# Four reorderings in a fused embedding, scan, attention and expert kernel: the scan's tails behind its mains, a bias on GpSimd, later weight loads, the last expert item in halves

**Trace summary.** One profiled execution on the slowest core, in us unless ns is written; L12 is line 12 of the kernel. 1 busy time (PEld: TensorE's weight loads), 2 busy tenths in 40 slices (PEclk: granted clock), 3 DMA queues, 4 the chain that ended last, 5 costly groups with the idle time before them and its releaser, 6 DMA issues.

```text
span 948.0 us, 13363 instructions
## 1 busy us (share of the span) xinstructions
PE 738.0 (78%) x4941; PEld 626.1 (66%) x4941; DVE 550.7 (58%) x1388; ACT 317.0 (33%) x721; POOL 229.8 (24%) x243
## 2 busy tenths in 40 slices
PE   3177999899898972554288788787956999999993
PEld 3166867576695651112287677676956999999993
DVE  2278999757430049766246565714823777777770
ACT  0022211021233211462155544422311556666650
POOL 3540122111100000002512222430072024444432
PEclk9678977767689995556589889997896999999997
DMA  8700200000100022003800000010045167777742
GB/s 211 181 2 2 101 1 1 1 1 1 50 1 0 1 68 57 1 1 87 239 4 3 3 3 5 4 67 0 2 150 215 47 192 219 226 227 224 219 110 57
DMA packets 36476, 70.70 MB, mean 75 GB/s; under 512 B 6862, under 2 KB 27434, under 8 KB 34076
## 3 DMA queue, kind: packets, MB, share of 16 engines
q0 software_dynamic: 12128, 45.63, 16.4%
q1 hardware_dynamic: 24284, 24.23, 9.2%
HBM read 59.66 MB, written 10.67 MB: 74 GB/s over the span
## 4 chain that ended last, share of the span: by engine, by line
PE 61%; DVE 18%; issue 6%; DMA 4%; another core or an unknown queue 3%; ACT 3%; POOL 2%; SPq 2%; POOLq 0%; ACTq 0%; DVEq 0%
PE bank L1435 7%; PE bank L1156 4%; PE bank L1105 4%; PE bank L1404 3%; PE bank L1407 3%; PE bank L1408 3%; PE bank L1406 3%; PE bank L1405 3%; PE bank L1129 2%; PE bank L1365 2%; PE bank L1166 2%; PE bank L1106 2%; PE bank L1080 1%; PE bank L1276 1%
## 5 line engine op out<-in xcount | busy, mean ns | idle before, releaser
L1940 DVE TENSOR_SCALAR big<-bank 128x256 f32<-128x256 f32 (+1 forms) x126 | 52.2, 414 | 63.5 <-PE bank L1408 42.9
L992 ACT ACTIVATE big<-bank 128x256 f32<-128x256 f32 (+1 forms) x126 | 47.6, 379 | 65.5 <-PE bank L1408 41.8
L1884 DVE TENSOR_REDUCE amx<-bank 128x3 f32<-128x423 f32 (+1 forms) x48 | 26.0, 542 | 69.4 <-PE bank L1276 52.5
L668 POOL TENSOR_TENSOR big<-big,arc 128x423 f32<-128x423 f32 (+1 forms) x48 | 38.1, 816 | 106.5 <-DVE arc L1904 106.5
L701 POOL DMA_INDIRECT total<-big,goal x32 | 53.7, 1679 | 26.0 <-ACT big L982 14.7
L1404 PE MATMUL bank<-x_lead,w_lead 128*128 128x256 f32 x192 | 56.2, 293 | 0.0
L1407 PE MATMUL bank<-x_both,w_lead 128*128 128x256 f32 x192 | 54.5, 284 | 0.0
L1408 PE MATMUL bank<-x_both,w_rest 128*128 128x256 f32 x192 | 54.2, 282 | 0.0
L1406 PE MATMUL bank<-x_lead,w_rest 128*128 128x256 f32 x192 | 54.0, 281 | 0.0
L1405 PE MATMUL bank<-x_rest,w_lead 128*128 128x256 f32 x192 | 53.8, 280 | 0.0
L1105 PE MATMUL bank<-wreg,mreg 128*64 128x141 f32 x192 | 52.3, 361 | 0.0
(11 more groups left out here) (476 smaller groups left out, 2114.9 us busy)
## 6 DMA issues: line engine op xcount, KB each, us to landing
x_slots<-creg SPq DMA_DIRECT2D x2, 1552.0 KB, 17.6
big<-x_slots SPq DMA_DIRECT2D x16, 194.0 KB
big<-in_patches SPq DMA_DIRECT2D x1, 1536.0 KB, 7.7
areg<-in_e_gate_up SPq DMA_DIRECT2D x1, 1536.0 KB, 23.9
shared_lead<-in_e_gate_up POOLq DMA_DIRECT2D x1, 1536.0 KB, 6.8
wreg<-in_ffn_w SPq DMA_DIRECT2D x1, 1152.0 KB
out<-total SPq DMA_DIRECT2D x2, 423.0 KB, 3.9
wreg<-in_in_w SPq DMA_DIRECT2D x2, 419.0 KB
```

The costliest lines, as they stand in the source:

```text
L992: nc.scalar.activation(GS[:, n % 3, 0:w], bank[2 * (n % 2)][:, 0:w], ACT.Silu).then_inc(S["g_silu"], 1)
L1940: v.tensor_scalar(UM[:, n % 3, 0:w], bank[2 * (n % 2) + 1][:, 0:w], 10.0, -10.0, ALU.min, ALU.max).then_inc(S["u_clip"], 1)
```

**Starting point.**

| | us |
|---|---|
| median of 3 runs (946.16 to 948.92) | 946.45 |
| profiled execution, its own time | 949.83 |
| span of the profile | 948.0 |
| TensorE busy (78% of the span) | 738.0 |
| VectorE busy (58%) | 550.7 |
| ScalarE busy (33%) | 317.0 |
| GpSimd busy (24%) | 229.8 |

**Task.**

```python
h = concatenate([tok(x, W, b), txt(x_txt, emb)], axis=1)          # 8 x 141 x 192
h = h + scan_block(layernorm(h))
h = h + quantised_ffn(layernorm(h))
h = h + attention(layernorm(h))
h = h + experts(layernorm(h))

# in scan_block, for each of two directions, 6 heads of 64, state 16:
state = state * dA_t + (dt_t * x_t) * B_t
y_t   = state @ C_t

# attention:
out = softmax(q @ k.T / 8) @ v @ w_o + b_o

# experts: top 2 of 8, weights normalised
gate = minimum(x @ W1, 10); up = clip(x @ W3, -10, 10)
y    = expert_shared(x) + sum_e combine[:, e] * ((silu(gate) * up) @ W2)
```

**Patch.** In the scan the six main matmuls of an iteration come first and the six tail matmuls after them. The attention bias is loaded into all partitions and added to the residual by GpSimd ahead of the softmax's normalisation; the nine bias matmuls go. The weights of routed tiles 1 and 2 (counted from 0) are requested only once the rows of tile 0 have been read. Down products count their semaphore per half of 128 slots; the last item's second half goes to a bank of its own, each half is scaled and added as it comes, and the down product of the item before it moves between the last item's gate and up blocks.

```diff
@@ -259,7 +259,7 @@
         Vt = area(mreg, 4 * HID + TP, [P, 2, HID // 2])
         TAILS = [lead_rest(f"tail_{n}", wreg_at, 4 * NQK + KH * D + m * NB * R, NB * R, F32R) for m, n in enumerate(("lead", "rest", "both"))]
-        abo = sb("abo", [1, D])
+        abo = sb("abo", [P, D])
         QW = 2 * L
@@ -406,6 +406,15 @@
         TOK = lambda kind, c: (SHARED[c] if kind == "shared" else GCH) * P
+        def halves(g):
+            return sum(TOK(*x) // P for x in ITEMS[:g])
+        def result(g, q):
+            o = bank[6] if q and g == len(ITEMS) - 1 else bank[4 + g % 2]
+            return o[:, q * D:(q + 1) * D]
         def emptied(g):
@@ -508,7 +517,7 @@
                 load(v_both[half * DB:(half + 1) * DB, :], i["w_v"][DA:D, :], "ld_att")
             load(awo, i["w_o"].rearrange("(k p) n -> p k n", p=P), "ld_att")
-            load(abo[:, :], i["b_o"], "ld_att")
+            load(abo[:, :], i["b_o"].partition_broadcast(P).rearrange("p a n -> p (a n)"), "ld_att")
@@ -661,6 +670,9 @@
                 pool.tensor_copy(TAILS[m][:, :].rearrange("p (b n) -> p b n", n=R), tails).then_inc(S["att_rest"], 1)
+            pool.wait_ge(ln_x, 3 * TT)
+            pool.tensor_tensor(H[:, :, :], H[:, :, :], abo[:, :].unsqueeze(1).to_broadcast([P, TT, D]), ALU.add)\
+                .then_inc(S["const_ready"], 1)
             for b in range(NB):
@@ -696,8 +708,8 @@
                 else:
                     pool.wait_ge(S["total_in"], 32)
-                pool.wait_ge(S["y_out"], GCH * (j + 1))
                 for q in range(GCH):
+                    pool.wait_ge(S["y_out"], GCH * j + q + 1)
                     pool.indirect_dma_start(out=total, in_=YS[:, j % 2, q * D:(q + 1) * D], in_offset=None,
@@ -715,6 +727,7 @@
                                             out_offset=bass.IndirectOffsetOnAxis(ap=at, axis=0))\
                         .then_inc(S["scattered"], 16)
+            pool.wait_ge(ld_slots[0], 16)
             for j in (1, 2):
@@ -724,7 +737,7 @@
                     pool.wait_ge(S["gu_mm"], 2 * KH * g)
                     load_weights(j + 2, GATE_UP, "e_gate_up", ld_w)
-                    pool.wait_ge(S["e_mm"], g)
+                    pool.wait_ge(S["e_mm"], halves(g))
                     load_weights(j + 2, DOWN, "e_down", ld_down)
@@ -974,12 +987,12 @@
                 j = ITEMS[g][1]
-                act.wait_ge(S["e_mm"], g + 1)
                 act.wait_ge(S["slot_meta"], 2 * (j + 1))
...
                     act.wait_ge(S["added"], 16 * GCH * (j - 1))
                 for q in range(GCH):
-                    nc.scalar.activation(YS[:, j % 2, q * D:(q + 1) * D], bank[4 + g % 2][:, q * D:(q + 1) * D], ACT.Copy,
+                    act.wait_ge(S["e_mm"], halves(g) + q + 1 if g == len(ITEMS) - 1 else halves(g + 1))
+                    nc.scalar.activation(YS[:, j % 2, q * D:(q + 1) * D], result(g, q), ACT.Copy,
                                          scale=share[:, j * GCH + q:j * GCH + q + 1]).then_inc(S["y_out"], 1)
@@ -995,9 +1008,11 @@
                     if OWN <= n + 4 < STEPS:
                         lead_w(n + 4)
+                    if n == STEPS - KH + 2:
+                        output(g - 1)
                 if 1 <= g < len(ITEMS) - 1:
                     lead_x(g + 1)
-                if g and ITEMS[g - 1][0] == "routed":
+                if 0 < g < len(ITEMS) - 1 and ITEMS[g - 1][0] == "routed":
                     output(g - 1)
@@ -1102,9 +1117,12 @@
                 for h in range(NH):
                     q, r = h // 2, (h % 2) * 64
-                    mm(o[r:r + 64, q * L:(q + 1) * L], dtx[:, p, h * 64:(h + 1) * 64], MM[:, p, h, :], start=True, stop=False)
+                    mm(o[r:r + 64, q * L:(q + 1) * L], dtx[:, p, h * 64:(h + 1) * 64], MM[:, p, h, :],
+                       start=q == 0, stop=False, skip_group_check=True)
+                for h in range(NH):
+                    q, r = h // 2, (h % 2) * 64
                     last = mm(o[r:r + 64, q * L + P:(q + 1) * L], dtxr[:, p, h * 64:(h + 1) * 64], MMr[:, p, h, :],
-                              start=False, stop=True)
+                              start=False, stop=True, skip_group_check=True)
                 last.then_inc(S["y_ready"], 1)
@@ -1362,8 +1380,8 @@
                 o = bank[t % 4][0:rows(t), 0:D]
                 for k in range(KH):
-                    mm(o, OA[:, k, t * P:t * P + rows(t)], awo[:, k, :], start=k == 0, stop=False)
-                mm(o, ones[0:1, 0:rows(t)], abo[:, :], start=False, stop=True).then_inc(S["wo_mm"], 1)
+                    last = mm(o, OA[:, k, t * P:t * P + rows(t)], awo[:, k, :], start=k == 0, stop=k == KH - 1)
+                last.then_inc(S["wo_mm"], 1)
@@ -1406,6 +1424,8 @@
                         mm(o, wh[:, b], xb, start=False, stop=False)
                         mm(o, wl[:, b], xb, start=False, stop=True).then_inc(S["gu_mm"], 1)
+                    if n == STEPS - KH + 1:
+                        down(g - 1)
@@ -1432,9 +1452,9 @@
                     for k in range(KH):
                         at = k * SLOTS + q * P
-                        last = mm(bank[4 + g % 2][:, q * D:(q + 1) * D], HH[:, g % 2, at:at + P], W[:, W2 + k * D:W2 + (k + 1) * D],
+                        last = mm(result(g, q), HH[:, g % 2, at:at + P], W[:, W2 + k * D:W2 + (k + 1) * D],
                                   start=k == 0, stop=k == KH - 1)
-                last.then_inc(S["e_mm"], 1)
+                    last.then_inc(S["e_mm"], 1)
@@ -1443,7 +1463,7 @@
                         pe.wait_ge(S["slots_ready"], 1)
                     turn_slots(ITEMS[g + 1][1])
-                if g:
+                if g and g != len(ITEMS) - 1:
                     down(g - 1)
@@ -1924,6 +1944,7 @@
                 if i < NB:
                     sums(i, 2)
+            dve.wait_ge(S["const_ready"], 23)
             for t in range(TT):
@@ -1947,7 +1968,7 @@
                     dve.wait_ge(S["hh_ready"], n)
                     if g >= 2:
-                        dve.wait_ge(S["e_mm"], g - 1)
+                        dve.wait_ge(S["e_mm"], halves(g - 1))
                 v.scalar_tensor_tensor(out=HH[:, g % 2, m * SLOTS:m * SLOTS + w], in0=GS[:, n % 3, 0:w], scalar=SILU_LIMIT,
@@ -2120,7 +2141,7 @@
                 c, k = ITEMS[g][1], SHARED[ITEMS[g][1]]
-                dve.wait_ge(S["e_mm"], g + 1)
+                dve.wait_ge(S["e_mm"], halves(g + 1))
                 h = H[:, GCH * c:GCH * c + k, :]
```

**After the run.** New time over old: 0.9611, so faster.

The changed kernel took 911.02 us (median of 10 runs, 906.80 to 916.05) and the kernel before 947.68 us beside it (10 runs): ratio 0.9611, 95% interval 0.9582 to 0.9641, some 37 us faster. The prediction was 933.5 us, range 925 to 941. The profiled execution of after was a short one, 905.45 us with a span of 903.6, so the two traces differ by 44.4 us where the medians differ by 36.7.

The account below looks back on a forecast made before the run. TensorE was taken to bound the changed stretches, except between 690 and 725 us, where it mostly waits. Gains of 4.5 + 4.6 + 3 + 2.5 = 14.6 us, taken as 13, gave 933.5 us, 80% range 925 to 941.

Parts of the forecast that it names:

- all four places of the gain: Scan 4.5 us, attention bias 4.6, weights of the next tiles 3, end 2.5.
- The step on the scan's matmuls: Scan: six mains in a row save some 0.6 us in each of 16 iterations; 4 to 5 us remain on the path.
- The step on what bounds the scan: Scan: VectorE bounds about half of the 16 iterations, so only 4 to 5 us of the saving remain on the path.
- The bias: Attention bias: its matmul delays the next token tile by 0.52 us, nine times; 4.6 us go, GpSimd's replacement counts nothing.
- The weights: VectorE and TensorE starve from 714 to 723.4; sending weights after the first rows returns 3 us, less if the stall moves.
- The end, with the last item in halves: End: item before emptied early, halves apart; first half available about 2 us after the last product begins; gain 2.5 us.
- The allowance of 1.6 us: Whole kernel: the sum of 14.6 us is taken as 13, since the clock and shifted waits usually eat some.

**Why the prediction was wrong.**

The direction and all four places of the gain were right; the size was not. The prediction was 933.5 us, 13 less than before; the kernel took 911.0, 37 less. The main cause of the measured outcome is the order of the scan's matmuls: with that one part alone the kernel took 928.3 us instead of 952.0, ratio 0.975, some 24 us, where the prediction put 4 to 5.

- **The step on the scan's matmuls failed in its price.** It expected a main in a row of mains to cost 0.14 us a pass, as the 128-column transposing matmuls do, instead of 0.19: 0.6 us less per iteration, with hardly a gain on the tails. Measured at the full clock (granted 1.00), the twelve products went from 3.57 to 1.33 us: mains from 0.19 to 0.073 us a pass, tails from 0.105 to 0.037. At the lower level (granted 0.50) they went from 5.87 to 2.36. Of the 24 us by which the forecast gain fell short, some 19 are this step's. Two things lay behind the 0.19, neither in the prediction.

  First, going from 128-row mains to 13-row tails and back costs time of its own. TensorE's weight loads (PEld) pause 0.19 us ahead of the tails' weights, six times in an iteration before (first line) and once after:

```profile
192.23 0.19 PEld L1106 LDWEIGHTS bank<-mreg 13*64 13x64 f32 x2 [0.19 <-issue]
183.26 0.43 PEld L1124 LDWEIGHTS bank<-mreg 13*64 13x64 f32 x12 [0.19 <-issue]
```

  Six alternations took 3.57 us, five with each tail one head behind its main 2.99, three, with two mains and then their two tails, 1.83. That the tail adds to its main's result is not the reason, since moving the tail one head back left the pause and the 0.60 us per alternation.

  Second, mains of 64 columns that write different halves of the PSUM partitions run side by side. With halves in turn they start in pairs, less than 0.01 us apart, while within one half the starts lie 0.12 us apart. For one half alone the price of 0.14 was about right; that two halves run at once was missing. With mains first but the same half in a row the twelve took 1.75 us, and even there the halves overlapped in part.

  How the 2.24 us divide is an estimate. Had the passes of the second half followed those of the first, six main passes at 0.12 us and six tail passes at 0.06 would have come on top of the 1.33: 2.4 us. So some 1.2 us are the five alternations that went, 0.23 each, and some 1.1 the halves. These two prices give 1.8 us for two mains and two tails in turn and 3.0 for the tails one behind, as measured (1.83 and 2.99).

  The Trainium skill, page "TensorEngine Tiling (Array Packing)", section "Tiling Modes", says that changing the tiling mode drains TensorE and that different tiles can load and multiply in parallel. The pauses of 0.19 us and the mains that start in pairs agree with it; in which mode a matmul ran, no trace here names.

- **The step on what bounds the scan held.** The prediction let VectorE bound about half of the iterations, without a row for it. The windows of the first and the second eight iterations, before and then after, show just that:

```profile
107.14:174.08 66.94, 60.60 (x356) 44.70 (x356) 64.96 (x110) 8.49 (x24) 16.29 (x13) 0.82 0.11 36
174.08:250.76 76.68, 73.32 (x380) 52.06 (x380) 46.84 (x99) 11.91 (x27) 9.09 (x8) 0.71 0.06 16
105.36:171.67 66.31, 47.16 (x356) 38.25 (x356) 64.68 (x109) 8.49 (x24) 16.54 (x13) 0.77 0.11 36
171.67:223.47 51.80, 41.54 (x380) 33.90 (x380) 45.88 (x99) 11.91 (x27) 8.54 (x8) 0.84 0.08 24
```

  In the first eight VectorE (65 us of 67) set the pace, and they gained 0.6 us. In the second eight TensorE did (73 of 77), and they gained 24.9, some 3.1 an iteration, where the prediction had 0.6. What the path could get back stood in the trace of before, in the list of who waited for whom in the scan (columns: us in total, times, longest):

```profile
DVE areg L1647 <- PE bank L1106: 23.9, 9, 4.3
DVE areg L1618 <- PE bank L1080: 6.1, 9, 1.7
```

  VectorE waited 23.9 us for the last tail, and 6.1 us for the decay matmuls (the transposing ones, of the next iteration) that TensorE runs right behind the tails. The same list of after:

```profile
DVE areg L1638 <- PE bank L1095: 3.9, 5, 1.7
DVE areg L1667 <- PE bank L1124: 2.3, 3, 0.8
```

  The two waits fell by 23.8 us, and the scan by 25.5. Of the 45 us that TensorE was busy less, 25 were on the path. More could hardly come: with mains and tails in pairs (1.83 us an iteration) the kernel was as fast as with all mains first (1.33), since VectorE's 111 us bound both at about 120 us.

- **The bias was mis-sized, by the same kind of cost.** The prediction counted the 0.52 us of the nine bias matmuls, 4.6 in all. The output projection shrank by 6.2 us, since a token tile went from 2.67 to 1.95 us: the twelve full passes of the next tile had also taken 2.15 us instead of 1.95 behind the one-row matmul. The loads paused ahead of the bias and again behind it:

```profile
642.42 0.29 PEld L1366 LDWEIGHTS bank<-abo,ones 1*128 1x128 f32 x2 [0.23 <-issue]
642.94 1.92 PEld L1365 LDWEIGHTS bank<-wreg,big 128*128 128x128 f32 x12 [0.23 <-issue]
```

  After the change all 108 loads of the projection run without such a pause. The bias matmul had the columns of its neighbours (128 of weights, 192 moving) and differed in its rows alone, 1 against 128. GpSimd's addition cost nothing on the path: it took 3.86 us and ended 17.6 us before GpSimd's next work.

- **The weights were mis-sized but rightly placed.** The prediction put 3 us on requesting the weights of routed tiles 1 and 2 only behind tile 0's rows. With the requests sent early again, the stretch from the request of tile 0's weights to the down product behind the fourth shared item took 41.3 us instead of 35.6, as before the change (41.5): 5.7 us. VectorE's gap of 9.5 us, in which TensorE worked with pauses, went to 3.9 with the requests held back, and to 14.3 with them early again. The gap during the scatter, 10.11 us, stayed. What TensorE and VectorE lack in these gaps the trace does not name, and this stays open.

- **The end, with the last item in halves, was right**: 2.5 us forecast, 2.4 measured; the additions of the last item no longer wait for those of the tile before. (What the prediction calls the last addition, at 936.59, is the first of the last item's two.) **The allowance of 1.6 us** for the clock and shifted waits was not needed. One wait did grow by 1.3 us, TensorE's for the rows of an early tile (1.6 to 2.9). But the parts, 24 + 6.2 + 5.7 + 2.4 - 1.3, come to 37 us, the difference of the medians. The first part is a difference of medians and the others come from single traces, so that they meet so closely is partly luck. Of the 7 us more between the two traces, 5.7 lie in three stretches outside these parts, attention among them, where the granted clock was 0.93 before and 0.99 after; no run was made to assign them.

**What to carry to other kernels.**

Matmuls of different row counts should be grouped, not alternated, where accumulation in PSUM allows it, and those of 64 columns should write the two halves in turn. Price a TensorE reordering by the waits of the engine behind it, which stand in the list of waits (30 us here, of which 24 went), and stop where the other engine is full, as pairs did here. A time per pass read from matmuls of another shape (128 columns, 0.14 us) is no floor for these (64 columns in two halves, 0.073).

**What the runs showed of the hardware.**

- Going from 128-row to 13-row matmuls and back (64 columns each) cost about 0.23 us at the full clock, an estimate from six, five, three and one alternations in an iteration (3.57, 2.99, 1.83 and 1.33 us); the weight loads paused 0.19 us each time.
- A one-row matmul between full ones cost 0.72 us a time, of which 0.52 was its own: 2.67 us a tile with it, 1.95 without. The weight loads paused 0.23 us ahead of it and behind it.
- Fp32 passes of 141 columns on 64-column weights started 0.12 us apart in one half of the PSUM partitions, and two halves ran at once: twelve passes took 0.87 us with the halves in turn (0.073 each) and 1.16 with the same half in a row, where they overlapped in part.
- While GpSimd scattered rows by indirect DMA, TensorE stood for 9.4 us before the change and 10.1 after it, VectorE for 9.2 and 10.5, both at once for 7.5 and 8.1; ScalarE ran three short instructions in between.
